# A decoder layer's first attention: exponentials of two neighbouring PSUM banks in one ScalarE instruction of 1024 columns

## The diff under test

In each group ScalarE waits for the scores of f = 1 (and so of f = 0) and runs one exponential over both banks of `col_ps`, 1024 columns, into `PT1[:, g, 0:2, :]`; it adds 2 to `exp1` when it ends. The tile f = 2 stays an instruction of its own. The waits of the other engines are as they were.

```diff
                 for j in range(N_T1):
-                    if on("A", t):
-                        act.wait_ge(scoresT1, N_T1 * a + j + 1)
+                    if on("A", t) and j % 3 == 0:
+                        act.wait_ge(scoresT1, N_T1 * a + j + 2)
                         if j == 0:
                             wait(act, pv1, 4 * a)
-                        nc.scalar.activation(PT1[:, j // 3, j % 3, :], BANKS[COL_BANKS1[j % 3]], ACT.Exp,
-                                             scale=0.25).then_inc(exp1, 1)
+                        nc.scalar.activation(PT1[:, j // 3, 0:2, :], col_ps[:], ACT.Exp, scale=0.25).then_inc(exp1, 2)
+                    if on("A", t) and j % 3 == 2:
+                        act.wait_ge(scoresT1, N_T1 * a + j + 1)
+                        nc.scalar.activation(PT1[:, j // 3, 2, :], BANKS["r1"], ACT.Exp, scale=0.25).then_inc(exp1, 1)
```

## The computation

```python
x = layernorm(x + attn(x, w_qkv, w_out))         # 16 heads; keys: first 16, and the last 128 before the query
x = layernorm(x + xattn(x, ctx_1024))            # one head of 256, causal
x = layernorm(x + ffn_attn(x))                   # 8 heads of 32, nested widths
# in attn, S = 256, window 128, prefix 16, scale 1/4:
scores = q @ k.T * scale                         # causal; local keys in (q-128, q] or key < 16
out = softmax(scores) @ v
```

## Where the time went without the edit

| | |
|---|---|
| median of 3 runs | 701.69 us (701.48 to 705.61) |
| profiled execution, its own time | 703.16 us |
| its span in the profile | 701.4 us |
| TensorE matmul busy | 648.3 us, 92% |
| VectorE busy | 495.2 us, 71% |
| ScalarE busy | 351.1 us, 50%, 788 instructions |
| GpSimd busy | 279.0 us, 40% |
| mean granted TensorE clock | 0.983 of full speed |

### Profiler output for the unedited kernel

How to read it: one execution, slowest core, us unless ns; L and a number is a source line. 1 busy time by engine, 2 the same in 40 slices (tenths; PEclk the granted TensorE clock), 3 DMA queues, 4 the chain that set the end, 5 groups by cost and what they waited for, 6 DMA issues and landing times.

```text
span 701.4 us, 17895 instructions
## 1 busy us (share of the span) xinstructions
PE 648.3 (92%) x6118; PEld 466.7 (67%) x6138; DVE 495.2 (71%) x1820; ACT 351.1 (50%) x788; POOL 279.0 (40%) x492
## 2 busy tenths in 40 slices
PE   7888899999999999999999999999999999979875
PEld 5546667767767777667767776677776776656553
DVE  4657386868678687778778777778878686856352
ACT  2134546464555646465464646465464646435331
POOL 3133445344234445334334544434344534414320
PEclk9899999999999999999999999999999999999998
DMA  8843325160613325070513426061432516000000
GB/s 276 227 150 101 111 67 161 48 195 30 194 50 105 105 78 162 31 209 30 170 56 93 131 72 168 31 199 41 133 93 73 155 45 182 32 17 16 1 16 16
DMA packets 46893, 71.38 MB, mean 102 GB/s; under 512 B 3760, under 2 KB 39280, under 8 KB 43760
## 3 DMA queue, kind: packets, MB, share of 16 engines
q1 hardware_dynamic: 46832, 70.67, 34.2%
HBM read 41.30 MB, written 29.36 MB: 101 GB/s over the span
## 4 chain that ended last, share of the span: by engine, by line
PE 59%; DVE 19%; issue 9%; ACT 7%; POOL 3%; DVEq 1%; ACTq 0%; POOLq 0%
PE misc L864 6%; PE acc L864 6%; PE acc L1124 4%; PE misc L870 4%; PE row_ps L931 4%; PE col_ps L1096 3%; ACT PT L584 3%; PE misc L1148 3%; PE row_ps L864 2%; PE row_ps L953 2%; PE misc L1002 2%; DVE Q L701 2%; DVE nmax L671 2%; PE acc L1071 2%; POOL rstd L433 2%
## 5 line engine op out<-in xcount | busy, mean ns | idle before, releaser
L433 POOL TENSOR_TENSOR rstd<-vare,minus_half 128x2 f32<-128x2 f32 (+1 forms) x48 | 38.7, 806 | 199.0 <-DVE nmean L643 150.5
L716 DVE CUSTOM_DVE_ANT_0 unused<-row_ps,CST 128x256 f32<-128x256 f32 x256 | 92.6, 419 | 8.1 <-issue 7.8
L426 POOL TENSOR_TENSOR parts<-rest,parts 128x512 bf16<-128x512 f32 x32 | 42.2, 1319 | 135.3 <-ACT parts L490 135.3
L418 POOL TENSOR_SCALAR_AFFINE_SELECT PT<-PT 128x512 f32<-128x512 f32 x128 | 81.9, 640 | 0.0
L584 ACT ACTIVATE PT<-col_ps 128x512 f32<-128x512 f32 x128 | 69.7, 602 | 12.0 <-PE col_ps L1098 11.9
L749 DVE RECIPROCAL rsum<-acc 128x128 f32<-128x128 f32 (+1 forms) x64 | 36.9, 615 | 48.8 <-PE acc L1071 48.7
L864 PE MATMUL acc<-XT,W 128*128 128x256 f32 x256 | 68.9, 388 | 0.1
L706 DVE TENSOR_REDUCE nmax<-row_ps 128x4 f32<-128x512 f32 x64 | 43.3, 680 | 22.8 <-PE row_ps L926 22.7
L931 PE MATMUL row_ps<-K,Q 96*128 96x256 bf16 x256 | 49.7, 275 | 2.8 <-DVE nmax L716 2.2
L413 POOL TENSOR_TENSOR pool_fence<-minus_half 128x1 f32<-128x1 f32 x128 | 24.9, 194 | 68.5 <-ACT PT L584 67.7
L584 ACT ACTIVATE PT<-row_ps 128x512 f32<-128x512 f32 x64 | 38.4, 600 | 24.9 <-PE row_ps L1104 24.9
(11 more groups left out here) (167 smaller groups left out, 1704.2 us busy)
## 6 DMA issues: line engine op xcount, KB each, us to landing
stacks_dram<-parts SPq DMA_DIRECT2D x32, 384.0 KB, 4.0
Q<-stacks_dram SPq DMA_DIRECT2D x16, 768.0 KB, 5.6
K<-stacks_dram SPq DMA_DIRECT2D x16, 768.0 KB, 6.0
stacks_dram<-parts SPq DMA_DIRECT2D x32, 256.0 KB, 3.5
XT<-in_xT SPq DMA_DIRECT2D x16, 256.0 KB, 3.4
stacks_dram<-parts SPq DMA_DIRECT2D x32, 128.0 KB, 2.5
XR<-in_x SPq DMA_DIRECT2D x16, 256.0 KB, 2.7
CT<-in_ctxT SPq DMA_DIRECT2D x16, 256.0 KB, 3.2
```

The source lines that it names most:

```text
L418: nc.gpsimd.affine_select(p, p, [[0, 4], [1, P]], ALU.is_ge, fill_zero, base=0, channel_multiplier=-1).then_inc(select1, 1)
L426: nc.gpsimd.tensor_tensor(parts[:, i, 2, :, :].rearrange("p m t -> p (m t)"), rest[:, i, :], parts[:, i, 1, :, :].rearrange("p m t -> p (m ...
L433: nc.gpsimd.tensor_tensor(rstd[:, i:i + norms, :], vare[:, i:i + norms, :], minus_half[:, 0:2 * norms].rearrange("p (n q) -> p n q", q=2), ...
L716: last = nc.vector.tensor_tensor_reduce(unused[:, h, :], row_ps[:, (j + 1) % 2, u * S:u * S + S], mask_last[:], -1.0, 3.0e38, ALU.add, ALU ...
```

## Forecast, written ahead of the run

The prediction took TensorE to set the pace, waiting while ScalarE reads both banks in a 2.0 us turn. A delay of 0.9 to 1.0 us in each of 16 steps summed to about 15 us, giving 716.5 us, range 707 to 722.

## On the chip

The edit cost 2.2% of the run time.

| | before | after |
|---|---|---|
| median | 703.55 us (701.48 to 705.61, 4 runs) | 718.25 us (715.99 to 722.22, 4 runs) |
| ratio | | 1.0223, 95% interval 1.0189 to 1.0258 |
| profiled execution: its time, its span | 703.16, 701.4 | 722.22, 720.4 |

The kernel became 2.2% slower, 14.7 us on the medians. The profiled execution of the changed kernel is the slowest of its four, so its span overstates the loss: 19.0 us. Its mean granted TensorE clock is 0.975, that of the other three 0.981 to 0.986 and that of the profiled execution before 0.983.

A forecast was written before the change was run, and what follows sets the result against it.

The forecast's parts named there:

- TensorE sets the pace there: Around one group series TensorE works 6.01 of 6.10 us in fixed order, with little else to do between two groups' scores.
- that reduction: Idle 0.83 us of TensorE in the later stretch may absorb a little, leaving 0.9 to 1.0 us in each step.
- the way in which the time might have stayed the same: Waits before the next step swallow the delay, or TensorE's other instructions cover the turn: 703 us; chance within 1% 0.12.
- ScalarE gains nothing: One instruction fewer per group on ScalarE is no gain in busy time: two overlapping 512s take 1.06 us together.
- The single term: One ScalarE exponential of 1024 columns takes 1.1 us, at about 1 ns a column.
- The turn: Ring of ScalarE and TensorE over both banks: 1.1 us exponentials, 0.8 us score tiles, 0.1 us two handovers: 2.0 us.
- the delay arises before the third group's scores: In each step the third group's scores start at 354.05 instead of 352.98, 1.05 us late.
- other work of TensorE covers most of the next turn: Group 0's products and a score tile (1.0 us) cover most of it; the fourth group starts 1.1 us late.
- The sum: A delay of 0.9 to 1.0 us in each of 16 steps adds about 15 us.
- The time of 716.5 us: Forecast time of the whole changed kernel, range 707 to 722; chance of slower by over 1% 0.84.

## Looking back

### Why the prediction was right

The main cause of the loss: the two PSUM banks that carried the score tiles no longer alternate, and TensorE, which sets the pace, waits for ScalarE in each of the 16 steps (one sequence passes the first attention in each). In eleven steps of the full pipeline the kernel became 11.6 us longer (449.93 us instead of 438.32) at the same granted clock of 1.00, while TensorE's busy time grew by 1.1 us. With two instructions of 512 columns put back, but both waits kept joint, the same eleven steps took 449.99 us and the kernel 721.92 us: the width of the instruction has no part in it.

Point by point:

- That TensorE sets the pace there, with no slack to take up a delay: right. It was busy 6.01 of 6.10 us in that place before the change. Its scores for the third group of a step started 0.97 us later (put at 1.05) and those of the fourth 1.03 us later (put at 1.1), and the steps became 1.06 us longer on average, so nothing of the delay was swallowed. The prediction had taken about 0.1 us off it in each step, for idle time of TensorE that might absorb a little; that reduction didn't come. This also answers the way in which the time might have stayed the same.
- That ScalarE gains nothing: right. It was busy for 352.1 us with 724 instructions and 351.1 us with 788. The single term was mis-sized: one exponential of 1024 columns was put at 1.1 us and took 1.02 us, against 1.06 to 1.11 us for two overlapping ones of 512. The figure came from a line through 408 ns at 320 columns and 602 ns at 512. But 408 ns is the mean of a group that mixes two shapes, though the page names only one. Kept apart by shape, the trace of the kernel before has:

```profile
L570 ACT ACTIVATE PT<-col_ps 128x320 f32<-128x320 f32 x32 | 14.0, 438 | 34.7 <-PE col_ps L1047 34.7
...
L570 ACT ACTIVATE PT<-col_ps 128x256 f32<-128x256 f32 x32 | 12.1, 377 | 0.0
```

From 438 and 602 ns, 0.85 ns a column, the estimate would have been 1.04 us.

- The turn, in which ScalarE reads both banks and then TensorE refills both, put at 2.0 us: measured at 1.98 to 2.01 us, but partly by errors that cancel. The exponential was 0.08 us shorter than put, the two handovers took 0.16 us (0.06 to TensorE, 0.10 to ScalarE) instead of 0.1, and the score tiles 0.82 instead of 0.8.
- Which of the two new waits matters: the prediction named both and didn't weigh them. With two exponentials of 512 that wait for both score tiles, but each bank refilled on its own, the kernel took 708.41 us against 703.13 us before (eleven steps: 3.3 us longer). With each exponential starting on its own tile, but neither bank refilled before both are read, it took 710.87 us (5.9 us longer). Together the waits cost 11.6 us, more than the sum, 9.1: only with both is the fourth group's turn lengthened again, by 0.22 us a step where the last two groups alone had the wide instruction.
- That the delay arises before the third group's scores, and other work of TensorE covers most of the next turn: right. With the wide instruction in the first two groups alone the eleven steps were 8.4 us longer, and in the last two alone 2.1 us.
- The sum, 15 us from 0.9 to 1.0 us in 16 steps: measured 14.7 us on the medians. The steps in the middle cost 1.06 us each, and 16 of those would be 17 us, so the match is partly luck. The five steps at the ends run with other work beside them and at other clocks: in the profiled executions the ends are 7.4 of 19.0 us, on the medians 3.1 of 14.7 us if the middle is the same. The medians also mix executions of different mean clock, and the time goes with it: 15 executions of the kernel before ran from 699.48 us at 0.988 to 706.07 us at 0.976. At 0.986 the changed kernel took 715.99 us and the kernel before, in that other series, 699.50 to 700.42 us, which is 15.6 to 16.5 us apart. What the ends cost wasn't explained step by step.
- The time of 716.5 us: 14.8 us above the median of three runs that was known, 701.69 us. A fourth execution moved that median to 703.55 us, so 718.25 us lies 1.75 us above the forecast while the loss itself is 0.1 us below.

The Trainium skill, in "Perfetto Trace Analysis", section Optimizing Tensor Performance, says that independent groups of matmuls should rotate through PSUM banks so that reading one out overlaps the next group's matmuls. This is what the two banks did before and what the change took away; the trace agrees, with 0.95 us of idle TensorE in a turn. The same page, section Optimizing Scalar/DVE Operations, says that grouping into larger operations can raise throughput if the engine is saturated, and gives ScalarE an overhead of about 51 ns per instruction on PSUM. ScalarE was busy 50% here, so by that rule too there was little to win; the trace shows 40 to 90 ns less for one of 1024 columns than for two of 512.

### What to carry to other kernels

Before two instructions over two banks become one, count what the banks' semaphores allow to overlap: a merge turns two half-turns that run side by side into one turn in which producer and consumer take turns, and its length is the sum of both plus two handovers. Compare that sum with the other work which the producer has between its two fills; where it has enough, as behind the last groups here, the merge costs little, and where it has only one tile, it costs the difference in every step. Saving instructions on ScalarE, which was half idle, gave nothing back here to weigh against it. And before a line is drawn through mean times of the page, ask for the groups by shape: one mean here stood for two widths.

### What the hardware showed

- Two back-to-back exponentials of 512 columns out of PSUM take 1.06 to 1.11 us from the start of the first to the end of the second, though one shows 0.60 us: they overlap by about 0.1 us. One of 1024 takes 1.02 us, so the merged instruction saves 0.04 to 0.09 us of ScalarE's time.
- A handover took 0.06 us from the end of ScalarE's exponential to the start of TensorE's matmul, and 0.10 us from the end of the last matmul to the start of the exponential.
- The ends of the kernel, where the pipeline fills and drains, run at a granted clock that differs between kernels and executions: the step from the fifteenth to the sixteenth sequence's first attention took 40.80 us at 0.96 before and 42.59 us at 0.92 after. In the middle the clock was 1.00 in all. With the wide instruction in the last two groups alone the kernel took 709.74 us against 702.59 us, of which 2.1 us are in the eleven middle steps, so differences of a few us in the total should be checked in the middle steps first. The time goes with the mean clock of the execution: the kernel before took 699.48 us at 0.988 and 706.07 us at 0.976. What decides the clock at the ends stays open.
